# Value products of 119 and 132 columns, and a router weight padded to 88 columns, in a two-layer gated cross-attention kernel

**Profiler page.** One profiled execution on the slowest core, in us unless ns is written; L12 is line 12 of the kernel. 1 busy time (PEld: TensorE's weight loads), 2 busy tenths in 40 slices (PEclk: granted clock), 3 DMA queues, 4 the chain that ended last, 5 costly groups with the idle time before them and its releaser, 6 DMA issues. The chain is left out here.

```text
span 1126.9 us, 24675 instructions
## 1 busy us (share of the span) xinstructions
PE 1020.2 (91%) x6968; PEld 894.1 (79%) x6969; DVE 626.0 (56%) x1874; ACT 460.6 (41%) x1088; POOL 309.0 (27%) x527
## 2 busy tenths in 40 slices
PE   4999999999999973999999999958999999928995
PEld 2788888888888863999999999837998888927774
DVE  2566766767667643333323333145988889745552
ACT  1344444443444422444444444412433444306663
POOL 3011222222212122222222222110122223335774
PEclk9998898998989866999999999967988899758998
DMA  6111321113211004011110111021122222022331
GB/s 188 50 51 55 108 64 59 59 62 103 70 59 49 11 19 117 29 38 34 37 34 29 36 33 31 5 71 37 50 65 66 63 67 59 28 85 84 98 105 38
DMA packets 57102, 66.12 MB, mean 59 GB/s; under 512 B 12895, under 2 KB 50904, under 8 KB 57057
## 3 DMA queue, kind: packets, MB, share of 16 engines
q1 hardware_dynamic: 48176, 46.77, 14.4%
q0 software_dynamic: 6816, 16.86, 4.2%
q10 hardware_dynamic: 2064, 1.98, 0.6%
HBM read 45.69 MB, written 21.72 MB: 60 GB/s over the span
## 5 line engine op out<-in xcount | busy, mean ns | idle before, releaser
L950 PEld LDWEIGHTS ps<-scratch 128*128 128x128 f32 x1560 | 186.7, 195 | 17.6 <-issue 8.1
L781 PEld LDWEIGHTS ps<-scratch 77*128 77x128 f32 x1536 | 194.5, 202 | 6.3 <-issue 2.7
L950 PE MATMUL ps<-scratch 128*128 128x128 f32 x1560 | 193.5, 280 | 3.8 <-ACT scratch L666 2.7
L781 PE MATMUL ps<-scratch 77*128 77x17 f32 (+1 forms) x1536 | 191.8, 272 | 0.8 <-ACT scratch L555 0.6
L961 PE MATMUL ps<-w2sb,scratch 128*128 x780 | 184.7, 383 | 0.5 <-ACT scratch L674 0.5
L961 PEld LDWEIGHTS ps<-w2sb,scratch 128*128 128x128 f32 x780 | 141.8, 190 | 22.4 <-issue 1.5
L674 ACT ACTIVATE scratch<-ps,b1T 128x128 f32<-128x128 f32 x390 | 109.0, 378 | 115.3 <-PE ps L961 115.2
L423 POOL TENSOR_TENSOR scratch<-scratch,eps 128x1 f32<-128x1 f32 (+1 forms) x142 | 26.3, 185 | 416.9 <-DVE scratch L1017 143.6
L555 ACT ACTIVATE scratch<-ps 77x512 f32<-77x512 f32 x192 | 104.1, 588 | 52.0 <-PE ps L767 50.9
L767 PE MATMUL ps<-ident,scratch 128*77 128x128 f32 x768 | 116.4, 302 | 6.4 <-DVE b2w L994 6.4
L1321 DVE TENSOR_SCALAR scratch<-scratch 128x256 f32<-128x256 f32 x78 | 32.3, 414 | 151.5 <-PE ps L936 136.3
(11 more groups left out here) (141 smaller groups left out, 1312.7 us busy)
## 6 DMA issues: line engine op xcount, KB each, us to landing
scratch<-slot_rows SPq DMA_DIRECT2D x78, 129.0 KB, 2.1
w1sb<-in_L_ffn_w_dram SPq DMA_DIRECT2D x16, 512.0 KB, 4.5
w2sb<-in_L_ffn_w_dram SPq DMA_DIRECT2D x16, 512.0 KB, 5.3
xres<-in_x_dram SPq DMA_DIRECT2D x16, 256.0 KB, 5.1
xres<-x_between_layers SPq DMA_DIRECT2D x16, 256.0 KB, 2.8
scratch<-in_ctx_dram SPq DMA_DIRECT2D x32, 77.0 KB
w1sb<-in_L_ffn_W_dram SPq DMA_DIRECT2D x16, 128.0 KB, 2.2
w2sb<-in_L_ffn_W_dram SPq DMA_DIRECT2D x16, 128.0 KB, 2.1
```

The lines of the kernel that those rows point to most:

```text
L781: ins = pe.matmul(ps[:, 6, h * (d + 1):(h + 1) * (d + 1)], pt_sb[g][:, k, :], vaug[:, h * (d + 1):(h + 1) * (d + 1)], start=True, stop=True)
L950: ins = pe.matmul(ps[:, 2 * r + n // 4, (n % 4) * P:(n % 4 + 1) * P], w1_tile[:, k, n * P:(n + 1) * P], f_xT[:, k, :], start=(k == 0), sto ...
```

**Starting point.**

| | before |
|---|---|
| median of 3 runs | 1126.23 us (1125.09 to 1128.42) |
| profiled execution | 1128.78 us, span 1126.9 us |
| TensorE matmul busy | 1020.2 us (91%), 6968 instructions |
| TensorE weight load busy | 894.1 us (79%), 6969 |
| VectorE busy | 626.0 us (56%) |
| ScalarE busy | 460.6 us (41%) |
| GpSimd busy | 309.0 us (27%) |
| mean granted TensorE clock | 0.909 |

**Task.**

```python
attn = softmax(logits)                             # per head: 256 x 77
out  = einsum('bhsz,bzhd->bshd', attn, val)        # the value products
...
logits_router = layernorm(x) @ wr + br             # 256 -> 8 experts
expert = argmax(logits_router)
```

**Change tried.** Each value product takes its head's own columns and those that follow them, VW heads in all: 7 heads of 17 columns (119) in layer 0, 4 heads of 33 (132) in layer 1. The surplus lands in PSUM columns of later heads, and the later products overwrite it; so the heads must come in rising order, which in layer 1 changes the order in which the two halves of the turned probabilities are used. Behind the last head the values have a pad of ones, and the surplus goes to unused columns of the bank. The router's weight is held in a tile of 88 columns, zeroed once by GpSimd, of which 8 are loaded; its product writes 88 columns for each half batch, and VectorE reads 8 of them.

```diff
+VW = {0: 7, 1: 4}
+VPAD = 16 * 17 + 6 * 17
...
-RK0 = LG0 + TPB * E
+LGW = 88
+RK0 = LG0 + TPB * LGW
...
-        wr = sb("wr", [P, NC, E])
+        wr = sb("wr", [P, NC, LGW])
...
+                if L == 0:
+                    sp.wait_ge(wr_zeroed, 1)
+                sp.dma_start(wr[:, :, 0:E], rows(wr0 if L == 0 else wr1)).then_inc(late, 16)
...
+            pool.memset(wr[:], 0.0).then_inc(wr_zeroed, 1)
...
-                    for g in range(2):
-                        pe.wait_ge(A["pt_sb", L], 2 * n + g + 1)
-                        for k in range(HG):
-                            h = (u % 2) * 8 + g * HG + k if L == 0 else (k // hpg) * HG + g * hpg + k % hpg
-                            ins = pe.matmul(ps[:, 6, h * (d + 1):(h + 1) * (d + 1)], pt_sb[g][:, k, :],
-                                            vaug[:, h * (d + 1):(h + 1) * (d + 1)], start=True, stop=True)
+                    for q in range(2 * HG):
+                        g, k = (q // HG, q % HG) if L == 0 else (q // hpg % 2, q // HG * hpg + q % hpg)
+                        if k == 0:
+                            pe.wait_ge(A["pt_sb", L], 2 * n + g + 1)
+                        h = (u % 2) * 8 + q if L == 0 else q
+                        wide = slice(h * (d + 1), (h + VW[L]) * (d + 1))
+                        ins = pe.matmul(ps[:, 6, wide], pt_sb[g][:, k, :], vaug[:, wide], start=True, stop=True)
...
-                                ins = pe.matmul(ps[:, 2, LG0 + j * E:LG0 + (j + 1) * E], xT[:, c, j * P:(j + 1) * P], wr[:, c, :],
+                                ins = pe.matmul(ps[:, 2, LG0 + j * LGW:LG0 + (j + 1) * LGW], xT[:, c, j * P:(j + 1) * P], wr[:, c, :],
...
-                        ins = dve.tensor_tensor(lg, bank2(LG0, TPB * E).rearrange("p (t e) -> p t e", e=E), over_t(brb[:]), ALU.add)
+                        ins = dve.tensor_tensor(lg, bank2(LG0, TPB * LGW).rearrange("p (t e) -> p t e", e=LGW)[:, :, 0:E], over_t(brb[:]), ALU.add)
```

More of the change, by code:

```diff
@@ L171, in flamingo_kernel @@
          r_x, r_st, r_mv, r_veps, r_rstd, lg, is_top, slot_of, tmax, tmax2, slot_f
-         ) = carve([P, TPB, D], [P, NC, S], [Z, D], [P, NC, Z], [P, NC, S], [P, NC, HG * Z], [Z, 16 * 17], [Z, 16 * 17],
+         ) = carve([P, TPB, D], [P, NC, S], [Z, D], [P, NC, Z], [P, NC, S], [P, NC, HG * Z], [Z, VPAD], [Z, VPAD],
                    [P, 2, GZ], [P, 2, GZ], [Z, HG, P], [Z, HG, P], [P, D], [P, NC, P],
@@ L231, in flamingo_kernel @@
             sem(n) for n in ("bias_zeroed", "bias_loaded", "bias_split", "bias_link", "vaug_ones"))
-        bq_done, b1_turned = sem("bq_done"), sem("b1_turned")
+        bq_done, b1_turned, wr_zeroed = sem("bq_done"), sem("b1_turned"), sem("wr_zeroed")
         wait_carried, pool_wait_carried = sem("wait_carried"), sem("pool_wait_carried")
@@ L296, in load_consts @@
                     sp.dma_start(wo[:], rows(w_o0)).then_inc(late, 16)
-                sp.dma_start(wr[:], rows(wr0 if L == 0 else wr1)).then_inc(late, 16)
+                if L == 0:
+                    sp.wait_ge(wr_zeroed, 1)
+                sp.dma_start(wr[:, :, 0:E], rows(wr0 if L == 0 else wr1)).then_inc(late, 16)
                 sp.dma_start(brb[:], (br0 if L == 0 else br1).partition_broadcast(P)).then_inc(late, 16)
```

**Effect.** The edit saved 3.1% of the run time.

| | before | after |
|---|---|---|
| median | 1127.33 us (4 runs, 1125.09 to 1129.33) | 1092.72 us (4 runs, 1089.29 to 1094.89) |
| ratio | | 0.9691, 95% interval 0.9658 to 0.9724 |
| profiled execution, its span | 1128.78 us, 1126.9 us | 1089.29 us, 1087.4 us |
| mean granted clock | 0.909 | 0.955 |

The change is 34.6 us faster by the medians.

What follows compares the result with a forecast made beforehand. TensorE was taken to bound the kernel in both attention stages. 23 us in layer 0 and 14 us in layer 1, with a fifth of low stretches staying, gave 30 us, less 6 us cost: 24 us, 1101 us, range 1088 to 1121 us.

Steps and rivals of the forecast that it cites:

- layer 0 gets back 23 us with the clock: Attention stage of layer 0: wider streaming keeps TensorE's clock up, returning 0.06 of 384 us, 23 us.
- In layer 1 not all comes back, 14 of 21 us: Attention stage of layer 1: with VectorE busy 167 of 194 us, an estimated 14 of 21 us return.
- A fifth of the low stretches stays: Both attention stages: a fifth of the low-clock stretches was expected to remain, so the gain is 30 us before costs.
- The wide products cost 4 to 9 us, 6 us in the sum: Value products and router: columns hide almost wholly behind weight loads, costing 4 to 9 us; 6 us was deducted.
- The router is a small matter: Router's product, widened from 8 columns: claimed to add little to the cost of wide products; no separate size given.
- The additional memset and the earlier wait: Memset ahead of the first transposes, earlier wait for layer 1's second transposed half: under 1 us together.
- The other side: Attention stages: x transfers or waits lower the clock, wider streams cost double in low stretches; about 1134 us; slower 0.09.
- The sum of 24 us: Whole kernel: forecast gain of 30 us from the clock less 6 us of cost, stated as giving 1101 us.

**Why the prediction was right, and where it was off.**

The main cause first: with narrow products TensorE's clock fell to 1.2 GHz again and again in the middle of the attention stages, although it was busy 99% of the time, and with the wide products it stays at 2.4 GHz. The granted clock there went from 0.94 to 1.00 in layer 0 and from 0.89 to 1.00 in layer 1, and the time from 1127.33 to 1092.72 us. With all of the change but the columns (order, layout, memset) the kernel took 1124.67 us, which is 0.9983 of before; with the wide value products and the old router it took 1093.38 us, and with products of about half the width (51 and 66 columns) 1101.37 us, at 1.00 in the middle of both stages too.

- *TensorE bounds the kernel in these stages, so that layer 0 gets back 23 us with the clock.* Right in kind. The stretch from the first to the last value product lost 23.6 us, but that it agrees so closely is luck: from the second batch to the last it lost 17.8 us, and most of the rest is a first batch of 28.6 us in place of 33.0 us, a time that differs from execution to execution (36.4 us in the kernel with wide value products and the old router).
- *In layer 1 not all comes back, 14 of 21 us.* Right in kind: 15.1 us over the whole stretch of value products, 7.7 us from the second batch to the last. So was the reason. At full clock TensorE waits there. Its waits between 790 and 930 us in the kernel after (engine, line, releaser; total, times, longest):

```profile
PE ps L733 <- ACT scratch L540: 6.6, 10, 0.8
PE ps L763 <- DVE scratch L1044: 0.6, 4, 0.2
PE ps L717 <- DVE scratch L1031: 0.5, 3, 0.2
```

  In the same stretch of the kernel before, the first of these was 1.0 us. One such wait in the timeline of the kernel after:

```profile
882.34 0.80 DVE L1073 TENSOR_TENSOR scratch<-scratch 128x616 f32<-128x616 f32 x1
...
883.18 0.72 ACT L553 ACTIVATE scratch<-scratch 128x616 f32<-128x616 f32 x1 [1.06 <-DVE scratch L1073]
883.80 0.28 ACT L540 ACTIVATE scratch<-ps 128x154 f32<-128x154 f32 x1
...
884.13 1.13 PE L733 MATMUL ps<-scratch,wq 128*128 128x256 f32 x4 [0.82 <-ACT scratch L540]
```

  VectorE's subtraction releases the exponential, ScalarE takes its small copy of the turned context only behind it, and the projection of q waits for that copy. VectorE, busy 126.11 of these 140 us, now sets part of the pace.
- *A fifth of the low stretches stays.* Wrong: none stayed in the middle of the stages. That term took 7 us off the 37 us of gain. It had no row behind it.
- *The wide products cost 4 to 9 us, 6 us in the sum.* Wrong, about 1 us in layer 0. The prices set side by side were not taken alike: 3.73 us over 32 was put at 0.117 us for a product of 128 columns, but 1.86 us over 16, which is 0.116 us, at 0.11 us for one of 17, and that gap is where 6 to 7 ns a product came from. The group did grow, by 0.07 to 0.08 us, but the next group gave it back. In the kernel with the router alone widened, at full clock (narrow value products):

```profile
123.83 1.86 PE L789 MATMUL ps<-scratch 77*128 77x17 f32 x16
125.54 1.11 PE L807 MATMUL ps<-wo,scratch 128*128 128x256 f32 x4
126.49 1.04 PE L773 MATMUL ps<-ident,scratch 128*77 128x128 f32 x8
```

  From the start of the value products to that of the transposes behind the next projection these are 126.49 - 123.83 = 2.66 us, and in the kernel after, with 119 columns, 213.43 - 210.78 = 2.65 us. The second group comes 0.07 us later and is 0.07 us shorter. A whole batch at full clock, from the sixth on, takes 22.56 to 22.65 us with 17 columns and 22.64 to 22.70 us with 119, on average 0.06 us more, 1 us over 16 batches. With 119 columns and the old router they take 22.59 to 22.65 us, so even that is not plainly the price of the wide value products. In layer 1 the batches at full clock alternate between 13.5 and 14.1 us with 33 columns and between 13.6 and 14.0 us with 132. Pricing a product by its group's duration and multiplying overstated the cost.
- *The router is a small matter.* It was priced as a cost only. With the router alone widened the kernel took 1111.83 us, 0.9886 of before.
- *The additional memset and the earlier wait are worth under 1 us.* Not contradicted: with them and without the columns the kernel took 0.9983 of before, which resolves about 3 us.
- *The other side: the clock falls for another reason, the x transfers or waits.* It did not come true. The x transfers do fall together with a low stretch (DMA share 0.85 to 0.91 at 325 to 330 us). But in the kernel before the clock fell at about 181.8 us, before any transfer of that burst had started:

```profile
181.50:182.00 0.50, 0.50 (x6) 0.82 0.00 0
182.00:184.00 2.00, 2.00 (x10) 0.50 0.70 154
```

  and in the kernel after every such burst in layer 0's middle passes at full clock, as this one:

```profile
310.00:312.50 2.50, 2.36 (x16) 1.00 0.98 348
```

  (start:end, length, TensorE busy, clock, DMA share, GB/s.) So transfers alone do not lower the clock. Whether narrow products would lower it without a burst close by is in no run. Waits are out: in layer 0's middle TensorE was idle for 2.8 of 300 us in the kernel before.

The sum of 24 us (which gives 1102 us rather than the 1101 us stated) was 11 us short of 34.6 us. With no stretch left, 7 us, and a cost of about 1 us in place of 6, the same working gives 36 us. That this comes near the measured gain is partly luck, since the terms differ: from the second batch to the last the two layers gained 25.5 us in the profiled executions, where 23 and 14 us were forecast with no stretch left, and the rest came at the starts and ends of the stages. In the profile of the kernel with wide value products and the old router, 29.5 us shorter than that of before, 26.2 us lie between the second batch and the last. The time, 1092.72 us, lies in the range of 1088 to 1121 us and well off its middle.

**What to carry to other kernels.**

Where TensorE is busy nearly all the time but its granted clock is under 1.00, look for runs of products that stream few columns behind a full weight load; columns that hide behind that load are nearly free, and here 119 in place of 17 cost at most 0.06 us in a batch of 22.6 us. Try the products just ahead of the fall first: 88 columns in the router's product, 1 us per batch, already took away most of the low stretches. Price such a change by whole periods at full clock, not by the duration of the group, and look at which engine comes next once the clock is back.

**What the runs showed of the hardware that was not expected.**

A high busy share does not hold the clock. The page on TensorE in the Trainium skill ("TensorE: Matmul & The Clock Gate", section "HAM oscillation — how this bites in real kernels") tells of a kernel whose clock falls during waits for transfers, and advises to keep such waits away or to pad M. Here the clock fell without them: in the 300 us of layer 0's middle TensorE was idle for 2.8 us in all. Padding the moving side helped all the same, even where the surplus is zeros: with only the router's product widened, by 80 columns of zeros, the clock rose from 0.94 to 0.98 and from 0.89 to 1.00.

The recorded clock can be wrong at the start of a trace. In the kernel with full value products and the old router the window from 20 to 60 us shows 1.00:

```profile
20.00:60.00 40.00, 36.18 (x178) 1.00 0.24 78
```

but its first two groups of sixteen value products took twice as long as a later one:

```profile
33.92 3.77 PE L789 MATMUL ps<-scratch 77*128 77x119 f32 x16
...
41.82 3.69 PE L789 MATMUL ps<-scratch 77*128 77x119 f32 x16
```

In the kernel after the same two took

```profile
33.11 2.04 PE L789 MATMUL ps<-scratch 77*128 77x119 f32 x16
...
37.59 1.99 PE L789 MATMUL ps<-scratch 77*128 77x119 f32 x16
```

So the durations, not the column of the clock, say at which level TensorE ran there, and the first batch differs by about 8 us (36.4 against 28.6 us) between two kernels with the same value products, as much as two variants under test may differ. The kernel before is read a little too high too: its first group of sixteen value products took 3.59 us, and a later one 1.86 us, while the clock at 20 to 34 us shows 1.00, so the 0.94 for the whole of its layer 0 is an upper bound.
